# Attention layers of a graph kernel: average, embedding and statistics move into the step of their own carry chain

### What is the reference?

```python
def gt_layer(edge_index, embeds, qT, kT, vT, ln_s, ln_b):     # N = 50000, E = 25000, D = 128, 8 heads of 16
    rows, cols = (edge_index[0], edge_index[1])
    rowE = embeds[rows]
    colE = embeds[cols]
    q = (rowE @ qT).reshape(-1, HEAD, hd)
    k = (colE @ kT).reshape(-1, HEAD, hd)
    v = (colE @ vT).reshape(-1, HEAD, hd)
    att = jnp.clip(jnp.einsum('ehd,ehd->eh', q, k), -10.0, 10.0)
    expAtt = jnp.exp(att)
    attNorm = jax.ops.segment_sum(expAtt, rows, num_segments=n)[rows]
    att = expAtt / (attNorm + 1e-08)
    res = (att[..., None] * v).reshape(-1, d)
    agg = jax.ops.segment_sum(res, rows, num_segments=n)
    out = agg + embeds
    return layernorm(out, 1e-06) * ln_s + ln_b

h = relu(layernorm(x));  embeds = h @ W_P_w + W_P_b + W_pos
embeds = gt_layer(edge_index, embeds, q1, ...)
embeds = gt_layer(edge_index, embeds, q2, ...)
x = x + embeds @ inv_w + inv_b
h = relu(layernorm(x))
H = l2_normalize_rows(h);  HtH = H.T @ H
out = relu(segment_sum((H @ W_gcn)[src] * norm, dst) + b_gcn + beta / n * (H @ HtH @ W_V))
x = x + l2_normalize_rows(out)
```

### What does the change do?

The group's average, embedding and statistics are done in step C, that of its own chain, and step D_ is gone: E, F, H, K and T (the later parts) each come one step sooner, and the stores (SC) too. On VectorE the average (`den`, `avg`) moves from the head of a step to behind `vals`, where it waits for the last carry of the same step. In layer 2 the block that makes the coefficients and `rw` moves from the end of the step to ahead of the average, and the embedding with its statistics now comes after the `x2_new` addition and before the statistics of `x2_new`. ScalarE's `std` and `rstd` belong to step C instead of D_. TensorE's and GpSimd's instructions keep their order. No arithmetic is added or removed.

```diff
--- before.py
+++ after.py
@@ -1210,8 +1210,8 @@
     last = layer == 2
     kinds = 2 if last else 1
     UN, LO, HI = 8, 13, 45
-    B, A, C, D_, E, F, H, K, T = 1, 2, 3, 4, 5, 6, 7, 8, 9
-    SC = 9 if last else 7
+    B, A, C, E, F, H, K, T = 1, 2, 3, 4, 5, 6, 7, 8
+    SC = 8 if last else 6
     END = EG + (K if last else F)
     STEPS = EG + SC
     VW = D + HEADS
@@ -1397,19 +1397,6 @@
             def step(s, m):
                 par, before = m % 2, (m - 1) % 2
 
-                gd, md = s - D_, m - D_
-                d2 = md % 2
-                if exists(gd):
-                    need(dve, carry_ready, (gd + 1) * ET)
-                    dve.tensor_scalar(den[:, 0, :, :], ps_a[:, :, D:VW], EPS_ATT, None, ALU.add).then_inc(den_ready, 1)
-                    need(dve, den_ready, gd + 1)
-                    dve.reciprocal(den[:, 1, :, :], den[:, 0, :, :]).then_inc(rec_ready, 1)
-                    need(dve, rec_ready, gd + 1)
-                    dve.tensor_tensor(
-                        avg[:, :, :].rearrange("p j (h d) -> p j h d", h=HEADS),
-                        ps_a[:, :, 0:D].rearrange("p j (h d) -> p j h d", h=HEADS),
-                        den[:, 1, :, :].unsqueeze(3).to_broadcast([P, ET, HEADS, HD]), ALU.mult).then_inc(avg_ready, 1)
-
                 ga, ma = s - A, m - A
                 a2 = ma % 2
                 if exists(ga):
@@ -1464,41 +1451,7 @@
                         vals[:, a2, :, 0:D].rearrange("p j (h d) -> p j h d", h=HEADS),
                         ps_kv[:, :, 1, :].rearrange("p j (h d) -> p j h d", h=HEADS),
                         vals[:, a2, :, D:VW].unsqueeze(3).to_broadcast([P, ET, HEADS, HD]), ALU.mult).then_inc(vals_ready, 1)
-                if exists(gd):
-                    need(dve, avg_ready, gd + 1)
-                    need(dve, n_ready, gd - 1)
-                    dve.tensor_tensor(emb[:, d2, :, :], avg[:, :, :], rrow[:, md % 8, :, 0:D], ALU.add).then_inc(emb_ready, 1)
-                    need(dve, emb_ready, gd + 1)
-                    tail = stats(emb[:, d2, :, :], 0, m, stat, gd)
-                if not last:
-
-                    g, mg = s - F, m - F
-                    if exists(g):
-                        if not isinstance(s, int) or s < EG + D_:
-                            tail.then_inc(mv_ready, 1)
-                        p2 = mg % 2
-                        need(dve, n_ready, g + 1)
-                        dve.tensor_tensor(e1s[:, p2, :, :], nrmd[:, p2, :, :], spread(c["ln1s"], P, ET, D),
-                                          ALU.mult).then_inc(scaled, 1)
-                        need(dve, scaled, g + 1)
-                        dve.tensor_tensor(rrow[:, mg % 8, :, 0:D], e1s[:, p2, :, :], spread(c["ln1b"], P, ET, D),
-                                          ALU.add).then_inc(new_ready, 1)
-                    elif exists(gd):
-                        tail.then_inc(mv_ready, 1)
-                else:
-
-                    g, mg = s - F, m - F
-                    if exists(g):
-                        need(dve, x2_mm, g + 1)
-                        need(dve, r_ready, g - 3)
-                        if not isinstance(g, int) or g >= 4:
-                            dve.wait_ge(new_stored[mg % 4], dma_count(g - 4, mg % 4, 4, 16 * ET))
-                        dve.tensor_tensor(x2[:, mg % 4, :, 0:W], ps_kv[:, :, :, :].rearrange("p j k d -> p j (k d)"),
-                                          rrow[:, mg % 8, :, EW:EW + W], ALU.add).then_inc(x2_ready, 1)
-                        need(dve, x2_ready, g + 1)
-                        tail = stats(x2[:, mg % 4, :, 0:W], 1, m, x2_stat, g)
-                    if exists(gd) or exists(g):
-                        tail.then_inc(mv_ready, 1)
+                if last:
 
                     g, mg = s - K, m - K
                     if exists(g):
@@ -1517,6 +1470,59 @@
                             o = dve.tensor_scalar(rw[:, p2, j, :], r[:, p2, j, :], inv[:, p2, j:j + 1],
                                                   w1[:, p2, j:j + 1], ALU.mult, ALU.mult)
                         o.then_inc(rw_ready, 1)
+
+                gd, md = s - C, m - C
+                d2 = md % 2
+                if exists(gd):
+                    need(dve, carry_ready, (gd + 1) * ET)
+                    dve.tensor_scalar(den[:, 0, :, :], ps_a[:, :, D:VW], EPS_ATT, None, ALU.add).then_inc(den_ready, 1)
+                    need(dve, den_ready, gd + 1)
+                    dve.reciprocal(den[:, 1, :, :], den[:, 0, :, :]).then_inc(rec_ready, 1)
+                    need(dve, rec_ready, gd + 1)
+                    dve.tensor_tensor(
+                        avg[:, :, :].rearrange("p j (h d) -> p j h d", h=HEADS),
+                        ps_a[:, :, 0:D].rearrange("p j (h d) -> p j h d", h=HEADS),
+                        den[:, 1, :, :].unsqueeze(3).to_broadcast([P, ET, HEADS, HD]), ALU.mult).then_inc(avg_ready, 1)
+
+                if last:
+
+                    g, mg = s - F, m - F
+                    if exists(g):
+                        need(dve, x2_mm, g + 1)
+                        need(dve, r_ready, g - 3)
+                        if not isinstance(g, int) or g >= 4:
+                            dve.wait_ge(new_stored[mg % 4], dma_count(g - 4, mg % 4, 4, 16 * ET))
+                        dve.tensor_tensor(x2[:, mg % 4, :, 0:W], ps_kv[:, :, :, :].rearrange("p j k d -> p j (k d)"),
+                                          rrow[:, mg % 8, :, EW:EW + W], ALU.add).then_inc(x2_ready, 1)
+
+                if exists(gd):
+                    need(dve, avg_ready, gd + 1)
+                    need(dve, n_ready, gd - 1)
+                    dve.tensor_tensor(emb[:, d2, :, :], avg[:, :, :], rrow[:, md % 8, :, 0:D], ALU.add).then_inc(emb_ready, 1)
+                    need(dve, emb_ready, gd + 1)
+                    tail = stats(emb[:, d2, :, :], 0, m, stat, gd)
+                if not last:
+
+                    g, mg = s - F, m - F
+                    if exists(g):
+                        if not isinstance(s, int) or s < EG + C:
+                            tail.then_inc(mv_ready, 1)
+                        p2 = mg % 2
+                        need(dve, n_ready, g + 1)
+                        dve.tensor_tensor(e1s[:, p2, :, :], nrmd[:, p2, :, :], spread(c["ln1s"], P, ET, D),
+                                          ALU.mult).then_inc(scaled, 1)
+                        need(dve, scaled, g + 1)
+                        dve.tensor_tensor(rrow[:, mg % 8, :, 0:D], e1s[:, p2, :, :], spread(c["ln1b"], P, ET, D),
+                                          ALU.add).then_inc(new_ready, 1)
+                    elif exists(gd):
+                        tail.then_inc(mv_ready, 1)
+                else:
+                    g, mg = s - F, m - F
+                    if exists(g):
+                        need(dve, x2_ready, g + 1)
+                        tail = stats(x2[:, mg % 4, :, 0:W], 1, m, x2_stat, g)
+                    if exists(gd) or exists(g):
+                        tail.then_inc(mv_ready, 1)
 
             dve.memset(cm[QUAD:, :, :, :], 0.0).then_inc(cm_cleared, 1)
             dve.memset(mv[:, :, :, :, :], 1.0).then_inc(cleared, 1)
@@ -1593,8 +1599,8 @@
                         need(act, nrm_ready, g + 1)
                         need(act, rw_ready, g - 1)
                         nc.scalar.activation(inv[:, p2, :], nrm[:, p2, :], ACT.Exp, scale=-0.5).then_inc(inv_ready, 1)
-                n = s - D_
-                if not isinstance(s, int) or D_ <= s < EG + (F if last else D_):
+                n = s - C
+                if not isinstance(s, int) or C <= s < EG + (F if last else C):
                     need(act, mv_ready, n + 1)
                     o = nc.scalar.activation(std[:, par, 0, :], mv[:, par, 0, :, 1], ACT.Ln, bias=c["eps"][:, 1:2])
                     if last:
```

### What did one profiled run look like?

The page is one execution under the profiler, slowest core; times in us unless marked ns, Lnnn a source line. Parts: engine busy times, 40 slices in busy tenths (PEclk is TensorE's granted clock), DMA queues, the critical chain, the costliest instruction groups (busy, mean ns, idle before and its releaser), DMA issues. The chain is left out here.

```text
span 4967.6 us, 81843 instructions
## 1 busy us (share of the span) xinstructions
PE 3978.8 (80%) x17865; PEld 3068.1 (62%) x17865; DVE 3416.7 (69%) x12813; ACT 2579.5 (52%) x7452; POOL 2608.7 (53%) x3390
## 2 busy tenths in 40 slices
PE   7886377777877677777758888888879996999997
PEld 2465366666766565555546666666657774776675
DVE  7997499999999655555545655455459996666564
ACT  0254377777777522222223433343359996555554
POOL 0177455555555477777764554545310002777775
PEclk9999699999999866666676766666689997999998
DMA  1032677777777544444432322222126665334342
GB/s 30 30 98 77 131 233 239 230 228 228 238 229 232 163 129 128 127 126 126 119 108 77 90 75 73 82 73 75 50 97 214 216 214 167 104 105 113 113 117 78
DMA packets 529993, 668.39 MB, mean 135 GB/s; under 512 B 132902, under 2 KB 391760, under 8 KB 529736
## 3 DMA queue, kind: packets, MB, share of 16 engines
q1 hardware_dynamic: 435656, 436.67, 29.0%
q0 software_dynamic: 94080, 229.20, 15.9%
HBM read 330.69 MB, written 356.05 MB: 138 GB/s over the span
## 5 line engine op out<-in xcount | busy, mean ns | idle before, releaser
L1541 ACT COPY carry<-ps_a 32x136 f32<-32x136 f32 x392 | 104.0, 265 | 968.8 <-PE ps_a L1640 963.2
L1970 POOL DMA_INDIRECT g_src_rows<-x_rows,g_gather_idx x196 | 191.2, 976 | 575.3 <-DMA g_gather_idx<-lists 510.6
L1344 POOL DMA_INDIRECT dst_rows<-embed,gather_idx x392 | 385.8, 984 | 153.2 <-issue 117.7
L1344 POOL DMA_INDIRECT src_rows<-embed,gather_idx x392 | 379.4, 968 | 119.5 <-issue 117.9
L1359 POOL DMA_INDIRECT x_rows<-x_new,final_idx x196 | 196.2, 1001 | 446.6 <-DVE x_new L1514 400.0
L1095 PE MATMUL ps_x<-w2c,e1T 128*128 128x256 f32 (+1 forms) x782 | 223.2, 426 | 248.2 <-DVE x L929 247.4
L1647 PE MATMUL ps_hth<-r,rw 128*128 128x256 f32 x784 | 376.8, 637 | 22.6 <-DVE rw L1517 22.6
L1638 PE MATMUL ps_a<-vals,same_src 128*128 128x136 f32 x784 | 251.8, 417 | 174.3 <-DVE avg L1408 115.3
L1058 PE MATMUL ps_hth<-r,rw 128*128 128x256 f32 x1564 | 377.5, 393 | 0.4 <-ACT rw L991 0.4
L1496 DVE TENSOR_TENSOR x_new<-ps_kv,src_rows 128x1024 f32<-128x1024 f32 x49 | 60.0, 1225 | 456.3 <-PE ps_kv L1669 456.3
L1852 PE MATMUL n_ps_z<-n_wsum,n_hT 128*128 128x256 f32 x1564 | 359.2, 379 | 0.4 <-DVE n_hT L1773 0.4
(11 more groups left out here) (249 smaller groups left out, 11436.1 us busy)
## 6 DMA issues: line engine op xcount, KB each, us to landing
embed<-xt SPq DMA_DIRECT2D x260, 396.0 KB
embed<-e SPq DMA_DIRECT2D x260, 198.0 KB
x_rows<-x SPq DMA_DIRECT2D x130, 396.0 KB, 4.4
n_x_in<-x_rows SPq DMA_DIRECT2D x130, 396.0 KB
xt<-in_x_dram SPq DMA_DIRECT2D x130, 384.0 KB
out_dram<-n_o_sb SPq DMA_DIRECT2D x130, 384.0 KB
keys<-sorted_key_rows SPq DMA_DIRECT2D x98, 256.0 KB, 3.5
krow<-key_rows SPq DMA_DIRECT2D x49, 256.0 KB
```

The lines of the kernel that those rows point to most:

```text
L1344: pool.indirect_dma_start(tile[:, slot, j, :], None, source[:, :], bass.IndirectOffsetOnAxis(idx[:, islot, kind, j:j + 1], 0)).then_inc(lo ...
L1970: pool.indirect_dma_start(tile[:, slot, j, :], None, t["X2"][:, :], bass.IndirectOffsetOnAxis(idx[:, islot, kind, j:j + 1], 0)).then_inc(l ...
```

### How long did it take before?

| | before |
|---|---|
| median of 3 runs | 4978.82 us (4974.18 to 4997.79) |
| the profiled execution's own time | 4969.32 us |
| its span | 4967.6 us |
| TensorE matmul busy (PE) | 3978.8 us, 80% |
| VectorE busy (DVE) | 3416.7 us, 69% |
| ScalarE busy (ACT) | 2579.5 us, 52% |
| GpSimd busy (POOL) | 2608.7 us, 53% |
| granted TensorE clock, mean | 0.83 |
| chain of the first group, first matmul | layer 1 at 1749.4 us; last one of layer 2 at 3597.6 us |

### Faster or slower?

Faster: a run takes 6.7% less time than it did.

The kernel after takes 4642.8 us (median of 4 runs, 4637.36 to 4646.49) against 4976.5 us before: a ratio of 0.9331, 95% interval 0.9302 to 0.936, or 334 us less. The profiled execution of after has a span of 4635.7 us (before 4967.6 us) and a mean granted clock of 0.883 (before 0.83). TensorE's busy time fell from 3978.8 to 3710.8 us although it does the same matmuls; VectorE's, ScalarE's and GpSimd's hardly moved (3422.5, 2583.3 and 2609.2 us).

What follows compares the result with a forecast made beforehand. The prediction took a TensorE and VectorE ring to set layer 2's step, with GpSimd's 15.7 us as floor; 49 steps shortened by 6.5 us save 318 us, giving 4660 us, range 4565 to 4855.

Steps and rivals of the forecast that it cites:

- The price of the gap through the clock: Layer 2, TensorE: 14.9 us of each step run at half clock; with the clock kept up, TensorE's step would be 14.1 us.
- The gap's own length: Layer 2, TensorE ahead of the chain: removing the wait for the average alone saves 49 x 2.45 = 120 us.
- What closes the gap: Layer 2, VectorE: moving the average into its 11 us idle time ahead of x_new lets the chain start without the 2.45 us wait.
- The sizes: Layer 2 step: 23.98 us before, 17.5 us after with short gaps in the chain; 49 x 6.5 = 318 us saved.
- The floor by GpSimd: Layer 2: twelve issues at layer 1's 1.31 us each bound a step at 15.7 us, a saving of about 405 us.
- Layer 1: Layer 1 is held by GpSimd's issues, which the change leaves alone; no gain but one step of the drain.
- other side: Rival: the wait turns into VectorE's for the last carry, layer 1 too, clock unchanged: 5100 us; slower was given 0.04.
- the shorter pipeline: Drain: one step gained, with no size given, and left out of the sum.

### Why was the prediction right, and where its reason was incomplete?

The main cause of the measured 334 us is the clock of TensorE in layer 2. In the kernel before, TensorE stood 2.45 us in the mean in each step, ahead of the carry chain, until VectorE had finished the average of the group before; behind that gap the granted clock was 0.50 through the chain in most steps. The change closes that gap, the clock of the same stretch of layer 2 goes from 0.68 to 0.97, and the mean step falls from 21.94 to 15.39 us.

- **The price of the gap through the clock: right.** The prediction took 120 us for the gap itself and more for the clock if it stayed up. With a wait of 2.42 us put back at the same place in the kernel after, the time rose by 277 us to 4919.8 us and the clock fell to 0.71; the wait's own length is worth 119 us at most. With eight useless matmuls a step put into the gap of the kernel before, the time fell by 263 us to 4716.6 us at a clock of 0.96, with the average as late as ever. So most of the gain is the clock's. The Trainium skill, "TensorE: Matmul & The Clock Gate", section "HAM oscillation — how this bites in real kernels", describes a matmul loop that waits for DMA at every turn, about 3 to 5 us by its figures, and starts each burst at the lower clock again. The trace agrees in kind, with shorter waits: behind a gap of 2.45 us in the mean the chain of most steps of the kernel before starts at a clock of 0.50, at 1.2 GHz, and the four H^T H matmuls of a link take 2.08 us there and 1.13 us after.
- **The gap's own length: too high.** The prediction put it at 2.45 us a step, 120 us in all. Two steps of the kernel before kept the full clock behind a gap of 2.28 us, and they took 15.82 and 15.83 us; the usual step of the kernel after, without the gap, takes 14.96 us. That is an estimate of 0.9 us a step, about 40 us in all, for the gap itself. In the gap's place TensorE now waits twice in most steps, about 0.74 and 0.41 us, for ScalarE's carries.
- **What closes the gap: half of it named.** The prediction put it down to the average, moved into the time in which VectorE idled ahead of x_new. It did not see the other move in the diff, of the block that makes the coefficients and `rw`, which stood between the statistics of x_new and the average. With that block alone moved in the kernel before, the time was 4620.6 us: the whole gain, and 22 us more. With the average alone moved, it was 4815.6 us, less than half of the gain: the wait for the average was gone, but TensorE then waited 2.16 us for `rw` instead. So the block had to move, and the move of the average was not needed. Why the whole change is 22 us slower than the block alone was not tested. The traces show that the mean step is longer (15.39 and 14.97 us), the usual one too (14.96 and 14.73 us), and that in the kernel after the chain's links wait 52.3 us for ScalarE's carries between 2620 and 3260 us, where with the block alone it is 14.3 us.
- **The sizes: both ends of the step too high by as much.** The prediction took one step of 23.98 us for all 49; the mean is 21.94 us, since some steps had the full clock before too. And it took 17.5 us for the step after, because short gaps would open in the chain, where 15.39 us came. Such gaps did open, 1.26 us a step (52.3 us in 82 waits, two in a step), but they cost less than was allowed. The difference, 6.48 us by the prediction and 6.55 us measured, is right because the two errors cancel: that the forecast of 4660 us came so near the measured 4642.8 us is in part luck.
- **The floor by GpSimd: its rate about right, its role not shown.** The prediction held that no step could be shorter than 15.7 us, the time of GpSimd's twelve issues at the rate of layer 1. In the kernel after GpSimd is busy for 482.02 of 640 us and waits another 144.0 us (48.8, 48.5 and 46.7) in which it only issues, 98% together; before it was busy for 333.52 us of the same stretch. So it is near its limit. But the usual step of 14.96 us is shorter than that floor, and between 2620 and 3260 us the trace lists no wait for gathered rows. The 39 steps from 2628.06 to 3238.45 us take 15.65 us in the mean, the long ones included, with 463 issues, 11.9 a step. GpSimd just kept up; that it sets the step is not shown.
- **Layer 1: right.** Layer 2 begins at 2517.4 us before and after. The prediction's other side had feared that the wait would only turn into one of VectorE for the last carry, in layer 1 too (its 5100 us counted 49 steps, those of one layer). In layer 1 VectorE now does wait for it (153.3 us in 42 steps between 1760 and 2400 us), but its wait ahead of q times k shrank from 198.2 to 68.3 us, and GpSimd's rate did not change.
- **Left out: the shorter pipeline.** The fill and the drain of layer 2 gave 9.4 and 7.4 us, which the sum did not hold.

That GpSimd gets the coefficients of the x rows earlier in the step is not the cause. Its wait for them did nearly vanish (220.6 us before and 10.7 us after, between 2620 and 3260 us). But the kernel before with filled gaps gained 263 us with the coefficients still made at the end of the step, and the wait fell to 53.2 us by itself; the kernel after with the gap put back lost 277 us with them made early, and the wait came back with 176.9 us.

### What carries over to other kernels?

Look for a wait of TensorE that comes once in each step, and read the granted clock on both sides of it: such a gap cost more than twice its own length here (277 us put back, against 119 us for its length), and filling it with useless matmuls is a quick way on the chip to learn what the clock is worth. Then follow back everything that stands on the other engine's queue between the event that starts the path and the instruction that TensorE waits for; moving a bystander out of that path can do as much as moving the instruction itself. When one wait is removed, look at what waits just behind it: here `rw` was hidden behind the average and took its place as soon as only the average was moved.

### What was not expected of the hardware?

In most steps of the kernel before the clock stayed at half through a chain in which TensorE was busy without a break, and rose only at the end of the step. Windows of the kernel before, from the start of the chain on to the matmuls that follow it:

```profile
3000.60:3002.20 1.60, 1.58 (x5) 1.08 (x5) 1.56 (x4) 0.00 (x0) 1.29 (x2) 0.51 0.20 71
...
3008.60:3011.80 3.20, 3.20 (x10) 2.34 (x9) 0.00 (x0) 0.27 (x1) 2.29 (x4) 0.50 0.33 85
...
3015.70:3017.50 1.80, 1.80 (x6) 1.40 (x5) 0.00 (x0) 1.80 (x5) 0.00 (x0) 0.50 0.27 105
3017.50:3019.40 1.90, 1.35 (x10) 1.13 (x8) 1.27 (x2) 1.87 (x6) 0.00 (x0) 0.95 0.00 0
```

So one gap of 2.32 us was followed by some 17 us at 0.50, from 3000.6 to 3017.5 us, with TensorE busy throughout; the clock rose during the product with `w2` into `ps_kv`, behind the chain.

Nor did the length of a wait tell alone whether the clock fell. A gap of 2.28 us left it up in two steps of the kernel before and not in others. In the kernel after, most steps have waits of about 0.74 and 0.41 us between the links and keep the full clock. In six steps, of 19.6 to 20.2 us, it fell. Five of these had a wait of 1.04 to 4.07 us (waits of 1.02 us at 2744.74 and 1.19 us at 3275.06 us left it up in others), but one had only the usual two:

```profile
2709.68 0.50 PE L1644 MATMUL ps_a<-vals,same_src 128*128 128x136 f32 x2 [0.74 <-ACT carry L1547]
...
2712.07 0.80 PE L1644 MATMUL ps_a<-vals,same_src 128*128 128x136 f32 x2 [0.41 <-ACT carry L1547]
...
2713.55 2.08 PE L1653 MATMUL ps_hth<-r,rw 128*128 128x256 f32 x4
```

What else decides it, these runs do not show.
